# A last stage of sums: the last pair of lines and the residual summed by PE instead of DVE and GpSimd

## The chip, the core and the metric

The kernel runs on one core of a Trainium2 chip. The metric is the device time of one execution, in microseconds (us). A core has engines that run side by side and meet only at semaphores: TensorE (PE in the profile; PEld is its weight load), VectorE (DVE), ScalarE (ACT), GpSimd (POOL) and SyncE (SP, which here only issues transfers). 16 DMA engines serve the transfers of all queues.

## The reference, cut to what matters

A cross attention and a mixture of experts, each with a layernorm before and a residual after. x is (64, 64, 256), that is 4096 tokens of 256 numbers, all in fp32.

```
x = x + xattn(layernorm(x), ctx, ctx)        # 32 heads of 8, 8 key heads; the result is x1 in the kernel
h = layernorm(x)
probs = softmax(h @ gate_w)                  # 32 experts
w, sel = top_k(probs, 8);  w = w / sum(w)
for each chosen (token, expert):             # 8 per token, up to a capacity per expert
    out[token] += w * ((silu(h @ w_gate[e]) * (h @ w_up[e])) @ w_down[e])
x = x + out
```

So the last step is, for each token, a sum of eight rows of 256 numbers (one for each chosen expert, zero where the capacity cut it) and of its row of x1.

## The kernel before, in words

The work has three stages, in this order. The first handles 32 tiles of 128 tokens: attention, x1 (kept in the on-chip memory SBUF as `x1`, 128 partitions x 32 x 256), routing, and scattering each token's row into a table in device memory, sorted by expert. It also fills `parts`, a device array with 8 rows per token, with zeros. The second stage (`frame_b` on each engine, 144 frames of two tiles of 128 rows) loads rows by expert, computes gate, up and down projections, and POOL scatters the weighted results into `parts` with indirect transfers (line 553).

The change lies in the third stage, which has 32 steps, one for each 128 tokens; I call a step a line. SP waits until all scatters have landed, and then loads line n of `parts` (1 MB: 128 partitions x 8 rows x 256) into one of eight buffers `part` (lines 490 to 496); for n of 8 and more it first waits for `totals` to reach n - 7, which says that the buffer's former line has been summed up. DVE sums in halves (lines 997 to 1011): rows 0 to 3 plus rows 4 to 7 (1024 columns, line 1001, counts `fours`), the first two of these plus the second two (512 columns, line 1005, `pairs`), and the last pair into a tile `total` (256 columns, line 1011, `totals`). In the n-th turn of its loop DVE does the first sum of line n, the second of line n - 1 and the third of line n - 2. There are four `total` tiles, and DVE waits for `finished` before it takes one again. POOL adds the line of x1 (lines 560 to 566; the profile gives line 565) into a quarter of one of two `done` tiles, which hold four lines each, and counts `finished`. ACT waits for four finished lines and issues their store to the output (0.5 MB, line 703); its landing counts `out_done`, for which POOL waits before it writes a `done` tile again. At the end SP waits for all `out_done`, each engine drains (the profile gives line 154 to these drains and the last semaphores), and all meet.

The order on each engine is the order of the program; nothing is planned. Each engine works through its own code, and the loops of the last stage are written out.

`ident` is the 128x128 identity in fp32; `bank(n)` is one of the eight banks of PSUM, 128 partitions x 512 fp32. Banks 0 to 3 hold in stage two `x_t_p` and `gu_p` and have no work in stage three.

Of the kernel before, what the change touches and what calls it, by code (L numbers as in the profile page):

```python
# [24 lines left out]
ALU = mybir.AluOpType  # L25
# [3 lines left out]
P = 128  # L29
B, S, E = 64, 64, 256  # L30
KV, G, D = 8, 4, 8
T = B * S
NT = T // P
# [74 lines left out]
def run_frames(eng, frame, ring, first, loop_from, loop_to, last, unroll=4):  # L108


    assert (loop_to - loop_from) % unroll == 0 and unroll % ring == 0
    for n in range(first, loop_from):
        frame(Step(n // ring, n % ring, ring))
    with eng.Fori(0, (loop_to - loop_from) // unroll) as i:
        for k in range(unroll):
            n = loop_from + k
            frame(Step(i * (unroll // ring) + n // ring, n % ring, ring))
    for n in range(loop_to, last + 1):
        frame(Step(n // ring, n % ring, ring))


def due(value):


    return not isinstance(value, int) or value > 0


def at_most(value, most):

    return min(value, most) if isinstance(value, int) else value  # L130
# [10 lines left out]
def settle(eng, turns):  # L141


    eng.sem_inc(turns, 1)


def build(nc, x, ctx_in, gate_w, w_gate, w_up, w_down, const, out):
# [6 lines left out]
    with ExitStack() as stack:  # L154
        def sem(name):
            return stack.enter_context(nc.semaphore(name))

        def sems(name, n):
            return [sem(f"{name}{i}") for i in range(n)]

        def allocate(where):
            def sb(name, shape, dt=F32):
                return where.enter_context(nc.sbuf_tensor(name, shape, dt))
            return sb


        sb = allocate(stack)
# [9 lines left out]
        x1 = sb("x1", [P, NT * E])  # L177
# [7 lines left out]
        def cc(name):  # L185
            return con[:, CONST_COLS[name]]
        ident = cc("ident")
# [3 lines left out]
        sb = allocate(phase_a)  # L191
# [52 lines left out]
        sb = allocate(phase_b)  # L244
# [13 lines left out]
        sb = allocate(phase_c)  # L258
        NPART = 8
        CR = 4  # L260
        part = [sb(f"part{i}", [P, K * E]) for i in range(NPART)]
        total = [sb(f"total{i}", [P, E]) for i in range(4)]
        done = [sb(f"done{i}", [P, CR, E]) for i in range(2)]
        phase_c.close()

# [2 lines left out]
        def bank(n, k=1):  # L268
            return psum[:, n:n + k, :].rearrange("p k c -> p (k c)")
# [11 lines left out]
        gu_p = [bank(2), bank(3)]  # L281
        h_t_p = [bank(4), bank(7)]
        y_p = [bank(5), bank(6)]

# [111 lines left out]
        pairs = sem("pairs")  # L398
        totals = sem("totals")
        finished = sem("finished")  # L400
        out_done = sems("out_done", 2)
# [98 lines left out]
        @block.gpsimd  # L500
        def _(pool):
            turns = pool_turns
            pool.memset(zeros[:, :], 0.0).then_inc(pool_ready, 1)
            pool.memset(half[:, :], -0.5).then_inc(pool_ready, 1)
            pool.wait_ge(consts_made, 11)
            pool.memset(pad_row[:, 0:ROW - 1], 0.0).then_inc(pool_ready, 1)
            pool.wait_ge(pool_ready, 3)

            def frame(s):
                t = s.pair  # L510

                def send(u, first, last):

                    for k in range(first, last):
                        pool.indirect_dma_start(out=table[:, :],  # L515
                                                out_offset=bass.IndirectOffsetOnAxis(ap=slot[u.r][:, k:k + 1], axis=0),
                                                in_=row[u.r][:, :], in_offset=None).then_inc(sent[u.r], 16)

                sent_first = K if isinstance(t.q, int) and t.n >= NT else K // 2
                if s.at(-4).within(NT):  # L520
                    u = s.at(-4)
                    pool.wait_ge(slots_made, u.n + 1)
                    pool.wait_ge(row_weighted, u.n + 1)
                    pool.wait_ge(row_named, u.n + 1)
                    pool.wait_ge(row_normed, u.n + 1)
                    settle(pool, turns)
                    send(u, 0, sent_first)
                lo = 0 if t.at(-1).within(NT) else 1
                hi = 2 if t.at(2).within(NT) else 1
                if lo < hi:  # L530
                    pool.wait_ge(var_made, t.n + 3)
                    if due(t.n + 2):
                        pool.wait_ge(shift_made, t.n + 2)
                    if due(t.n - 1):
                        pool.wait_ge(row_normed, t.n - 1)
                    if due(at_most(t.n + 2, NT)):
                        pool.wait_ge(q_normed, at_most(t.n + 2, NT))
                    pool.tensor_tensor(rstd[:, lo:hi], var_eps[:, lo:hi], half[:, lo:hi],
                                       ALU.pow).then_inc(rstd_made, 1)
                if s.at(-4).within(NT):  # L540
                    send(s.at(-4), sent_first, K)
            run_frames(pool, frame, 4, -2, 4, 28, NT + 3)

            pool.wait_ge(zero_out, 16 * NT)

            def send_parts(s):
                pool.wait_ge(y_copied, s.n + 1)
                pool.wait_ge(targets_made, s.n + 1)  # L550
                settle(pool, turns)
                for i in range(2):
                    pool.indirect_dma_start(out=parts[:, :],  # L553
                                            out_offset=bass.IndirectOffsetOnAxis(ap=targets[s.r][:, i:i + 1], axis=0),
                                            in_=y[s.slot(4)][:, i, :], in_offset=None, bounds_check=T * K - 1,
                                            oob_is_err=False).then_inc(put[2 * s.slot(4) + i], 16)
            run_frames(pool, send_parts, 8, 0, 8, NS - 8, NS - 1, unroll=16)


            for n in range(NT):  # L560
                g = n // CR
                pool.wait_ge(totals, n + 1)
                if n % CR == 0 and g >= 2:
                    pool.wait_ge(out_done[g % 2], 16 * (g // 2))
                pool.tensor_tensor(done[g % 2][:, n % CR, :], total[n % 4][:, :], x1[:, n * E:(n + 1) * E],
                                   ALU.add).then_inc(finished, 1)

        @block.scalar
        def _(act):
            turns = act_turns  # L570
# [127 lines left out]


            final = outf.rearrange("(g i p) e -> g p i e", p=P, i=CR)  # L700
            for g in range(NT // CR):
                act.wait_ge(finished, CR * (g + 1))
                act.dma_start(final[g], done[g % 2][:, :, :]).then_inc(out_done[g % 2], 16)

        @block.vector
        def _(dve):
# [287 lines left out]
            run_frames(dve, frame_b, 8, -1, 8, NS - 8, NS, unroll=16)  # L994


            for n in range(NT + 2):
                if n < NT:
                    a = part[n % NPART]
                    dve.wait_ge(part_in[n % NPART], 16 * (n // NPART + 1))  # L1000
                    dve.tensor_tensor(a[:, 0:4 * E], a[:, 0:4 * E], a[:, 4 * E:8 * E], ALU.add).then_inc(fours, 1)  # L1001
                if 0 <= n - 1 < NT:
                    a = part[(n - 1) % NPART]
                    dve.wait_ge(fours, n)
                    dve.tensor_tensor(a[:, 0:2 * E], a[:, 0:2 * E], a[:, 2 * E:4 * E], ALU.add).then_inc(pairs, 1)  # L1005
                if 0 <= n - 2:
                    a = part[(n - 2) % NPART]
                    dve.wait_ge(pairs, n - 1)
                    if n - 2 >= 4:
                        dve.wait_ge(finished, n - 5)  # L1010
                    dve.tensor_tensor(total[(n - 2) % 4][:, :], a[:, 0:E], a[:, E:2 * E], ALU.add).then_inc(totals, 1)  # L1011

        @block.tensor
        def _(pe):
# [158 lines left out]
            run_frames(pe, frame_b, 8, -1, 8, NS - 8, NS + 1, unroll=16)  # L1173


# [14 lines left out]
```

## Time and profile before

| | |
|---|---|
| median of 3 runs | 1005.36 us (998.66 to 1006.79) |
| the profiled execution | 1001.78 us, its span 999.9 us |
| mean granted TensorE clock | 0.853 of full |
| busy, share of the span | PE 76%, DVE 59%, ACT 52%, POOL 60% |

The span is the time from the first to the last instruction; the profiled execution's time has 1.88 us more around it. The rows below come from the page of this execution (its parts are numbered), and from questions to its trace. In a row with a line number, the engine and operation follow, then the tiles written and read ("out<-in"), then a count, busy time and the mean duration of one in ns; what stands behind the bar "idle before" is the time in which the engine stood idle just before these instructions, and what ended the wait.

### The profile page before, as it was taken

Reading aid. Unit: us, or ns where it says so; the run is one execution under the profiler, and the core shown is the slowest. Engines: PE = TensorE matmul, PEld = TensorE weight load, DVE = VectorE, ACT = ScalarE, POOL = GpSimd, SP = SyncE. Lnnn points to the kernel's source line nnn. Section 1 sums busy time; section 2 is a strip of 40 time slices with the busy share of each in tenths; the row PEclk is TensorE's granted clock in tenths of the full one; section 3 lists DMA queues with packets and bytes.
Section 4 is the critical chain, followed back from the end, with each engine's and each line's share of the span. In section 5 each row is a group of like instructions: output and inputs, shape, how many; then the busy total and the mean of one; then the engine's idle time right before and its main releaser. Section 6 shows DMA issues by size and latency. Waiting matters only on the chain.

```text
span 999.9 us, 25313 instructions
## 1 busy us (share of the span) xinstructions
PE 762.5 (76%) x6318; PEld 700.5 (70%) x6319; DVE 591.9 (59%) x2350; ACT 518.4 (52%) x1155; POOL 602.7 (60%) x618
## 2 busy tenths in 40 slices
PE   4888988888987888421999999999999999960000
PEld 4877887887886877410999989898999999950000
DVE  4777777777777777440444444444444435427996
ACT  5667667667667666100555655555555555530000
POOL 1026667667667676772466667676766676763543
PEclk9989778779779789655999999999999999985555
DMA  4457767677777687368565666566666666619995
GB/s 123 139 168 236 234 234 240 228 229 239 234 233 239 230 259 245 115 168 221 168 198 179 203 190 197 178 200 189 196 188 197 188 183 195 197 31 423 421 421 236
DMA packets 142586, 214.70 MB, mean 215 GB/s; under 512 B 49058, under 2 KB 105644, under 8 KB 138416
## 3 DMA queue, kind: packets, MB, share of 16 engines
q1 hardware_dynamic: 109872, 134.79, 42.8%
q0 software_dynamic: 26112, 72.53, 20.2%
q10 hardware_dynamic: 6528, 6.63, 2.2%
q14 instruction: 57, 0.47, 0.2%
q8 instruction: 17, 0.28, 0.1%
HBM read 98.61 MB, written 119.44 MB: 218 GB/s over the span
## 4 chain that ended last, share of the span: by engine, by line
PE 41%; DMA 9%; DVE 3%; issue 2%; ACTq 1%; POOL 1%; SPq 0%; ACT 0%; POOLq 0%; DVEq 0%
PE psum L1153 19%; PE psum L1163 12%; DMA part<-parts 7%; PE psum L1142 6%; PE psum L1171 3%; DMA table<-pad_row 2%; ACTq L668 1%; DVE part L1005 1%; DVE part L1001 1%; DVE total L1011 0%; POOL table L515 0%; DMA rows<-table 0%; ACTq L135 0%; POOL parts L553 0%; PE psum L1107 0%
## 5 line engine op out<-in xcount | busy, mean ns | idle before, releaser
L553 POOL DMA_INDIRECT parts<-y,targets x288 | 283.7, 985 | 155.8 <-issue 109.0
L515 POOL DMA_INDIRECT table<-row,slot x256 | 251.3, 982 | 88.1 <-issue 84.8
L1153 PE MATMUL psum<-w_gu,x_t 128*128 x1152 | 213.0, 328 | 0.0
L982 DVE SCALAR_TENSOR_TENSOR inner<-gated,weight,psum 128x96 f32<-128x96 f32 x288 | 77.5, 311 | 189.8 <-ACT gated L682 189.8
L1153 PEld LDWEIGHTS psum<-w_gu,x_t 128*128 128x128 f32 x1152 | 184.9, 191 | 0.3
L1163 PE MATMUL psum<-w_dn,h_t 96*128 x576 | 148.4, 379 | 1.9 <-ACT h_t L695 1.9
L690 ACT COPY y<-psum 128x512 f32<-128x512 f32 x144 | 84.4, 586 | 83.8 <-PE psum L1163 81.3
L1142 PE MATMUL psum<-con,rows 128*128 128x128 f32 x576 | 88.1, 276 | 35.2 <-DMA rows<-table 32.1
L1163 PEld LDWEIGHTS psum<-w_dn,h_t 96*128 96x128 f32 x576 | 105.3, 190 | 10.3 <-issue 2.4
L676 ACT COPY x_t<-psum 128x512 f32<-128x512 f32 x144 | 85.4, 593 | 47.0 <-PE psum L1142 46.5
L1032 PE MATMUL psum<-k_t,q_t 128*128 128x256 f32 x512 | 95.5, 341 | 0.0
L1043 PE MATMUL psum<-con,s_sub 128*128 128x128 f32 x512 | 89.5, 332 | 6.2 <-DVE s_sub L742 5.4
L1142 PEld LDWEIGHTS psum<-con,rows 128*128 128x128 f32 x576 | 66.9, 142 | 38.5 <-issue 37.0
L682 ACT ACTIVATE gated<-psum 128x192 f32<-128x192 f32 x144 | 47.5, 330 | 87.2 <-PE psum L1153 87.2
L956 DVE SCALAR_TENSOR_TENSOR weights<-con,expert_of,rows 128x32 f32<-128x32 f32 x288 | 59.2, 245 | 52.3 <-DMA rows<-table 30.2
L581 ACT ACTIVATE probs<-psum 128x1024 f32<-128x1024 f32 x64 | 66.0, 1031 | 43.4 <-PE psum L1043 43.2
L1057 PE MATMUL psum<-v_t,probs 128*64 128x18 f32 x2048 | 81.2, 224 | 3.0 <-ACT probs L581 2.9
L1032 PEld LDWEIGHTS psum<-k_t,q_t 128*128 128x128 f32 x512 | 83.0, 239 | 0.1
L735 DVE TENSOR_REDUCE s_max<-psum 128x16 f32<-128x1024 f32 x64 | 78.0, 1219 | 7.0 <-PE psum L1032 5.8
L1043 PEld LDWEIGHTS psum<-con,s_sub 128*128 128x128 f32 x512 | 76.0, 179 | 8.6 <-DVE s_sub L742 7.8
L1057 PEld LDWEIGHTS psum<-v_t,probs 128*64 128x64 f32 x2048 | 74.6, 155 | 9.4 <-ACT probs L581 4.2
L742 DVE TENSOR_TENSOR s_sub<-psum,s_max 128x1024 f32<-128x1024 f32 x64 | 78.4, 1224 | 1.1
(107 smaller groups left out, 1080.4 us busy)
## 6 DMA issues: line engine op xcount, KB each, us to landing
rows<-table SPq DMA_DIRECT2D x288, 148.5 KB
parts<-zeros SPq DMA_DIRECT2D x32, 1024.0 KB
part<-parts SPq DMA_DIRECT2D x32, 1024.0 KB, 14.0
parts<-y,targets POOLq DMA_INDIRECT x288, 2.4
x_q<-x SPq DMA_DIRECT2D x32, 128.0 KB
x_r<-x SPq DMA_DIRECT2D x32, 128.0 KB
table<-row,slot POOLq DMA_INDIRECT x256
out<-done ACTq DMA_DIRECT2D x8, 512.0 KB, 14.4
```

Of the source, the lines that this page charges most:

```text
L515: pool.indirect_dma_start(out=table[:, :], out_offset=bass.IndirectOffsetOnAxis(ap=slot[u.r][:, k:k + 1], axis=0), in_=row[u.r][:, :], in_ ...
L553: pool.indirect_dma_start(out=parts[:, :], out_offset=bass.IndirectOffsetOnAxis(ap=targets[s.r][:, i:i + 1], axis=0), in_=y[s.slot(4)][:, ...
L676: act.copy(x_t[f.slot(2)][:, :, :, :].rearrange("p i c t -> p (i c t)"), x_t_p[f.slot(2)]).then_inc(x_copied, 1)
L690: act.copy(y[b.slot(4)][:, :, :].rearrange("p i e -> p (i e)"), y_p[b.slot(2)]).then_inc(y_copied, 1)
L735: dve.tensor_reduce(s_max[u][:, :], scores_p[u].rearrange("p (x t) -> p x t", t=S), AX.X, ALU.max).then_inc(max_made[u], 1)
L742: dve.tensor_tensor(s_sub[u][:, :, :], scores_p[u].rearrange("p (x t) -> p x t", t=S), s_max[u][:, :].unsqueeze(2).broadcast_to([P, 16, S] ...
L1032: last = pe.matmul(scores_p[u][:, 2 * P * n:2 * P * (n + 1)], q_t[s.r][:, 2 * jp + gp, S * b:S * b + P], k_t[s.r][:, 2 * jp + b, :, :].rea ...
L1043: last = pe.transpose(scores_p[u][:, n * P:(n + 1) * P], flat[:, n * P:(n + 1) * P], ident)
L1057: last = pe.matmul(out_p[S * b:S * b + S, h:h + 2, :].rearrange("p h c -> p (h c)"), probs[u][:, n, S * b:S * b + S], v_t[t.r][:, b, j, :] ...
L1142: last = pe.transpose(x_t_p[f.slot(2)][:, (2 * i + c) * P:(2 * i + c + 1) * P], rows[f.slot(4)][:, i, c * P:(c + 1) * P], ident)
L1153: last = pe.matmul(gu_p[s.slot(2)][:, 2 * I * i:2 * I * (i + 1)], x_t[s.slot(2)][:, i, c, :], w_gu[:, c, bass.ds(at * (2 * I), 2 * I)], st ...
L1163: last = pe.matmul(y_p[b.slot(2)][:, i * E:(i + 1) * E], h_t[b.slot(2)][:, i, :], w_dn[:, bass.ds(at * E, E)], start=True, stop=True)
```

## The change

POOL's loop of the last stage and the `total` tiles go. DVE keeps the first two sums. PE adds the two halves of a pair and the line of x1 in one PSUM bank with three fp32 matmuls against the identity; it starts a bank again once ACT has copied it (`finished`). ACT copies the sum from PSUM into `done`, after the wait for `out_done` that POOL had, and issues the stores as before.

```diff
-        total = [sb(f"total{i}", [P, E]) for i in range(4)]
...
+        total_p = [bank(n)[:, 0:E] for n in range(4)]
...
 # POOL
-            for n in range(NT):
-                g = n // CR
-                pool.wait_ge(totals, n + 1)
-                if n % CR == 0 and g >= 2:
-                    pool.wait_ge(out_done[g % 2], 16 * (g // 2))
-                pool.tensor_tensor(done[g % 2][:, n % CR, :], total[n % 4][:, :], x1[:, n * E:(n + 1) * E],
-                                   ALU.add).then_inc(finished, 1)
...
 # ACT
-            for g in range(NT // CR):
-                act.wait_ge(finished, CR * (g + 1))
-                act.dma_start(final[g], done[g % 2][:, :, :]).then_inc(out_done[g % 2], 16)
+            for n in range(NT):
+                g = n // CR
+                act.wait_ge(totals, n + 1)
+                if n % CR == 0 and g >= 2:
+                    act.wait_ge(out_done[g % 2], 16 * (g // 2))
+                act.copy(done[g % 2][:, n % CR, :], total_p[n % 4]).then_inc(finished, 1)
+                if n % CR == CR - 1:
+                    act.wait_ge(finished, n + 1)
+                    act.dma_start(final[g], done[g % 2][:, :, :]).then_inc(out_done[g % 2], 16)
...
 # DVE
-            for n in range(NT + 2):
+            for n in range(NT + 1):
...
-                if 0 <= n - 2:
-                    a = part[(n - 2) % NPART]
-                    dve.wait_ge(pairs, n - 1)
-                    if n - 2 >= 4:
-                        dve.wait_ge(finished, n - 5)
-                    dve.tensor_tensor(total[(n - 2) % 4][:, :], a[:, 0:E], a[:, E:2 * E], ALU.add).then_inc(totals, 1)
...
 # PE
+            for n in range(NT):
+                a = part[n % NPART]
+                pe.wait_ge(pairs, n + 1)
+                if n >= 4:
+                    pe.wait_ge(finished, n - 3)
+                pe.matmul(total_p[n % 4], ident, a[:, 0:E], start=True, stop=False)
+                pe.matmul(total_p[n % 4], ident, a[:, E:2 * E], start=False, stop=False)
+                pe.matmul(total_p[n % 4], ident, x1[:, n * E:(n + 1) * E], start=False, stop=True).then_inc(totals, 1)
```

## Rows read from the trace of the kernel before

**Rows 1.** The page: busy tenths in 40 slices of the span, DMA engines.

```profile
DMA  4457767677777687368565666566666666619995
```

**Rows 2.** Chain of waits, 880 to 1000 us: start, duration, what.

```profile
by line: DMA part<-parts 56.0%; issue 8.3%; DVE part L1005 7.5%; DVE part L1001 5.4%; PE psum L1153 3.3%; PE psum L1163 3.1%; DVE total L1011 3.0%; POOL parts L553 2.0%; DMA parts<-y,targets 1.7%; SPq L495 1.0%; POOL done L565 0.7%; POOLq L
...
897.72 0.34 SPq L495
...
973.46 14.09 DMA part<-parts
```

**Rows 3.** Stretches: length, busy per engine (instructions), PE clock, DMA share, GB/s.

```profile
900.00:920.00 20.00, 0.00 (x0) 0.00 (x0) 15.11 (x17) 0.00 (x0) 5.70 (x4) 0.50 1.01 425
...
960.00:980.00 20.00, 0.00 (x0) 0.00 (x0) 18.72 (x22) 0.00 (x0) 8.66 (x8) 0.50 1.02 423
980.00:987.00 7.00, 0.00 (x0) 0.00 (x0) 6.73 (x8) 0.00 (x0) 2.35 (x3) 0.50 1.01 409
988.00:993.00 5.00, 0.00 (x0) 0.00 (x0) 4.07 (x6) 0.00 (x0) 3.67 (x4) 0.50 0.01 3
```

**Rows 4.** DMA, 897 to 1000 us: total; issues by line, median us to landing.

```profile
DMA packets 8881, 37.76 MB, mean 367 GB/s; under 512 B 688, under 2 KB 4784, under 8 KB 4784
...
part<-parts SPq DMA_DIRECT2D x32, 1024.0 KB, 14.0
```

**Rows 5.** Waits of SP, 897 to 1000 us: total, times, longest.

```profile
SPq L495 <- DVE total L1011: 63.8, 24, 8.1
```

**Rows 6.** Groups by line and shape, 880 to 1000 us.

```profile
L1001 DVE TENSOR_TENSOR part<-part 128x1024 f32<-128x1024 f32 x32 | 42.0, 1313 | 21.8 <-DMA part<-parts 20.9
L565 POOL TENSOR_TENSOR done<-total,x 128x256 f32<-128x256 f32 x32 | 41.7, 1310 | 55.1 <-DVE total L1011 40.8 <-DMA out<-done 14.3
L1005 DVE TENSOR_TENSOR part<-part 128x512 f32<-128x512 f32 x32 | 31.8, 994 | 0.0
L1011 DVE TENSOR_TENSOR total<-part 128x256 f32<-128x256 f32 x32 | 14.7, 462 | 0.0
```

**Rows 7.** Instructions of DVE in order of time: start, duration, what.

```profile
932.03 0.68 DVE L1005 TENSOR_TENSOR part<-part 128x512 f32<-128x512 f32 x1
932.64 0.42 DVE L1011 TENSOR_TENSOR total<-part 128x256 f32<-128x256 f32 x1
```

**Rows 8.** The page: the costliest groups, line 1163 of stage two.

```profile
L1163 PE MATMUL psum<-w_dn,h_t 96*128 x576 | 148.4, 379 | 1.9 <-ACT h_t L695 1.9
```

**Rows 9.** Chain of waits, end of stage two.

```profile
881.31 0.86 PE psum L1163 x4
...
888.30 0.28 issue
```

**Rows 10.** Instructions of PE in order of time, beginning of stage two.

```profile
474.23 2.76 PE L1153 MATMUL psum<-w_gu,x_t 128*128 x8
```

**Rows 11.** Stretches, as in Rows 3: PE at either granted clock.

```profile
412.00:416.00 4.00, 2.42 (x36) 2.21 (x36) 1.53 (x8) 0.51 (x2) 3.09 (x4) 0.50 0.35 119
...
474.00:477.00 3.00, 3.00 (x12) 2.91 (x11) 0.04 (x1) 1.87 (x2) 0.00 (x0) 0.50 0.66 197
...
890.00:892.00 2.00, 1.11 (x4) 0.68 (x4) 0.00 (x0) 0.60 (x2) 1.39 (x3) 1.00 0.02 0
```

**Rows 12.** Groups by line and shape, 880 to 1000 us: copies of ACT.

```profile
L690 ACT COPY y<-psum 128x512 f32<-128x512 f32 x5 | 2.9, 585 | 4.5 <-PE psum L1163 4.5
...
L695 ACT COPY h_t<-psum 96x256 f32<-96x256 f32 x5 | 1.9, 371 | 0.0
```

**Rows 13.** Instructions in order of time, 990 to 1001 us: the last add, the last store.

```profile
991.81 1.52 POOL L565 TENSOR_TENSOR done<-total,x 128x256 f32<-128x256 f32 x2 [0.36 <-DVE total L1011]
993.36 0.38 ACTq L703 DMA_DIRECT2D out<-done  x1
```

**Rows 14.** Instructions of line 154 (the program's end): durations in ns, first and last start.

```profile
L154 POOLq DRAIN  x1: 7522/7522/7522, 992.1 to 992.1; - x1
...
L154 SPq DRAIN  x1: 7/7/7, 996.5 to 996.5; - x1
```

## The prediction

> **What bounds the kernel now.** The change touches only the last stage, so I read that stage alone. The page's slices show where it lies: from the 37th of the 40 slices on the DMA engines stand at 9, 9, 9 tenths, which they do nowhere else [rows 1]. The chain of waits from 880 us on is, for 56.0%, loads of `parts` into the `part` buffers: the first is issued at 897.72 us, and the last one lands at 973.46 + 14.09 = 987.55 us [rows 2]. PE has no work in this stage at all.
>
> DVE looks almost as full as the DMA engines, so the stretches have to separate the two. From 900 to 987 us DVE is busy 15.11, 18.72 (of 20) and 6.73 (of 7) us, but the DMA share is 1.01 or more in each stretch, at 409 to 425 GB/s [rows 3]. The bytes fit: 37.76 MB at the 423 GB/s of 960 to 980 us are 89.3 us, and 987.55 - 897.72 is 89.8. That is 2.79 us per line (32 lines), which I call the pace. A load lands 14.0 us after its issue [rows 4], so 14.0 / 2.79 = 5 of the 8 buffers are always in flight. If DVE were the limit, loaded buffers would wait for DVE and few would be in flight. SP's own waits say the same from the other side: it waits 63.8 us for `totals`, in 24 pieces [rows 5]; that is the ring turning round, and the queue still never runs dry.
>
> So the DMA engines bound 897.7 to 987.6 us. What is left is the end: the last line must be summed, written out and waited for.
>
> **The change part by part.**
>
> *DVE.* It loses 32 sums of 256 columns (14.7 us). The pair sums of 512 columns have a mean of 994 ns [rows 6], but one took 0.68 us while POOL rested, and the next operation started 0.61 us after it began [rows 7]. DVE's line falls from 1.31 + 0.99 + 0.46 = 2.76 to about 1.31 + 0.68 = 2.0 us. Up to 987.55 us this is worth nothing, for the DMA engines cover it; only at the end it shortens a path.
>
> *POOL.* It loses 32 adds, 41.7 us [rows 6], all beside the loads except the last ones. Its queue is then empty from the last scatter on.
>
> *The ring.* SP may issue the load of line n when `totals` of line n - 7 is counted, now by PE. Before, a buffer was free about 2 paces + 2.76 = 8.3 us after landing, because DVE does the last sum of line n two loads later. Now it is one pace + 2.0 + PE's sums (1.3 to 2.8 us, below) = 6.1 to 7.6 us. Buffers come back earlier, so the DMA engines stay full. The new wait of PE (`finished`, four lines back) has nothing behind it but the next line. ACT's wait for `out_done` holds up its own copies, as POOL's did (14.3 us, [rows 6]); four PSUM banks stand in for four `total` tiles, so that slack is as before.
>
> *PE.* Three fp32 matmuls per line, 256 columns each. The matmuls of line 1163 have as many columns, and two records each (x576 for 288 matmuls, [rows 8]): four records take 0.86 us in the chain at full clock [rows 9], so a line's six take 1.29 us. In this stage the granted clock is 0.50 [rows 3], which is 1.2 GHz. At that level eight records of 192 columns took 2.76 us [rows 10]; for 256 columns that is 2.76 / 8 x 256 / 192 = 0.46 us each, 2.76 us per line, 0.03 under the pace. Both ends are hidden up to 987.55 us. Which one holds at the end? Busy throughout from 474 us, PE was still at 0.50 until 477 us, but a stretch with 2.42 us busy of 4 stayed at 0.50, while one with 1.11 of 2, just after full work, stayed at 1.00 [rows 11]. At the low level PE would be busy nearly all the time, which speaks for a rise; at the high level it is busy 1.29 of 2.79, which speaks for a fall. Rows lie on both sides, so I take the middle and keep both ends.
>
> *ACT.* 32 copies of 256 columns from PSUM: the 96x256 copy took 371 ns, the 128x512 one 585 [rows 12]; I take 0.37. They lie beside the loads, except the last.
>
> *Instructions.* PE's straight code grows by some 96 matmuls. No row shows PE fetching code under full DMA. The nearest is DVE's code of 96 operations here: of its 21.8 us of idle time 20.9 are DMA [rows 6], so 0.9 us at most is anything else. I take 0 and keep 0.9.
>
> *The end, step by step.* Before: the load lands at 987.55; sums, then POOL's two last adds from 991.81 to 993.33; ACT issues the last store at 993.36 [rows 13]; SP, which waits for it to land, drains at 996.5. But the span does not end there. POOL's drain begins at 992.1 and takes 7.52 us, to 999.6; the last event of the span at 999.9 [rows 14]. So about 3.1 us at the end belong to POOL's drain, behind its last adds. After: POOL's last work is the scatters, and the first load at 897.72 waits for these, so its drain is over long before.
> - Last load 987.55, first sum of line 31 to 988.86 (1.31), pair sum of line 30 to 989.47 (0.61), of line 31 to 990.08.
> - PE, full clock: line 30 from 989.47 to 990.76, line 31 to 992.05, and 0.16 until the last record is out (a record spans 379 ns where one follows each 215): 992.2. 1.2 GHz: 2.76 per line, 995.15.
> - ACT's copy and its start: 0.42, so the store is issued at 992.6 or 995.6.
> - From issue to SP's drain 996.5 - 993.36 = 3.1 us; and 0.3 from the last drain to the end.
> That gives 996.1 or 999.0, against 999.9: a gain of 3.8 or 0.9 us, in the middle 2.4. One thing runs against it: with buffers done earlier, the store of the group before last shares more of the engines with the last loads. The engines fall silent at 988.0 (0.01 from 988 on, [rows 3]), so the last load can land at most 0.45 us later; I take 0.3. The sum is -2.1 us, between -3.8 and +0.5 (low clock, 0.45 and 0.9 added). The profiled execution took 1001.78 us (999.9 and 1.88 around it), so it would take 999.7. It is a run 3.6 us below the median of 1005.36; on that median the forecast is 1003.3.
>
> **The rivals.**
>
> *POOL's drain stays at the end* (it would be a wait for something else than POOL's own adds). For it: POOL had finished its adds 6 us before the drain ended [rows 13, 14]. Against: it begins beside POOL's last adds, and no other engine has work after SP's drain. Then 3.1 us of the gain are gone: +1.0, about 1006.4. Chance 0.15.
>
> *DVE was the bound, and taking POOL away frees it.* The pair sums would save 31.8 - 32 x 0.68 = 10.0 us, the removed sums 14.7: 24.7 us, about 980.7. For it: DVE's 18.72 of 20 us, and pair sums that take nearly twice as long beside POOL [rows 3, 6, 7]. Against: the DMA share of 1.01 and the five loads in flight. The Trainium skill, "SBUF — State Buffer", section "SBUF: two separate sides", says the port pair that VectorE and GpSimd share is an exclusive lock, so whoever starts second waits for the whole instruction. By that rule DVE should gain as this rival says; the trace agrees on the lock, but not that DVE is what the stage waits for. Chance 0.03.
>
> *PE becomes the bound at 1.2 GHz* (slower). It decides once a line takes PE more than 2.79 us, and 2.76 is close. A handover that is not hidden, at the 0.28 us that passed in the chain before PE started after ACT's copy [rows 9], makes 3.04 us. The first load would land 31 paces before the last, at 901.1, and its pair sum be done at 905.9 (a pace and 2.0 later); 32 lines then end at 1003.2, and the end (0.42 + 3.1 + 0.3) brings 1007.0: +7.1, about 1012.5, and twice that handover 1021. Against: a PE that is the bound never waits for the handover, and one that is always busy was given the full clock within this trace. Chance 0.05.
>
> **How the numbers follow.** The forecast, a small gain at the end, has 0.77; the drain has 0.15, a freed DVE 0.03, a slow PE 0.05. About 1%, 10 us, is what a measurement can tell from no change. Forecast and drain both lie within it: 0.92. Faster by more than 1%: 0.03; slower: 0.05. The runs before lie between 998.66 and 1006.79, so the range takes 998.66 - 2.1 = 996.6 at the low end and the drain's 1006.4 with the spread of 1.4 above the median, cut to 1007.5; the second and third rival stay outside.
>
> **What would show it.** Last load still landing at 987 to 988.5 us with the DMA share near 1.0: the bound is right. POOL's drain early and the span's end within 0.5 us of SP's drain: the gain is where I put it. Six PE records per line in 1.3 or 2.8 us, and the granted clock at 990 us, decide between the ends. Wrong: DMA share below 0.95 between 900 and 985 us, or loads that land in under 10 us, which would mean that PE, ACT or the ring is late; or a stage shorter by 10 us or more.

## The result, and the profile after

Over 22 runs each, the changed kernel took a median of 997.17 us against 1002.27 before: a ratio of 0.9945, with a 95% interval of 0.9925 to 0.9965. That is 5.5 us (3.5 to 7.5) less, about half a per cent. The ratio goes by the fast runs alone (those at most 1.5% above the fastest of their kernel), so it is not quite the ratio of the two medians. The profiled execution of the changed kernel has a span of 997.9 us, against 999.9 before.

Most of this stands at the very end. This is the chain of waits of the changed kernel from 985 us on (start, duration, what); it answers to the steps behind the last load [rows 2, 13].

```profile
973.30 15.96 DMA part<-parts
989.27 0.02 issue
989.29 1.23 DVE part L998
990.52 0.61 DVE part L1002
991.13 0.04 issue
991.18 0.70 PE psum L1172 x2
991.88 0.43 PE psum L1173 x2
992.31 0.43 PE psum L1174 x2
992.74 0.43 PE psum L1172 x2
993.17 0.43 PE psum L1173 x2
993.60 0.45 PE psum L1174 x2
994.05 0.02 issue
994.07 0.37 ACT done L697
```

Read it downwards: the last load lands at 989.27 us, DVE does the first sum of the last line and the pair sum of the line before it, PE the three matmuls of each of the last two lines (two records each), ACT copies. The store follows at 994.47. From the last landing to that store 5.2 us pass; before it was 993.36 - 987.55 = 5.8. So the sums became only 0.6 us faster. The rest is in the last instructions of the changed kernel (line 154, durations in ns, start), which answer to [rows 14]:

```profile
L154 POOLq DRAIN  x1: 8243/8243/8243, 895.7 to 895.7; - x1
L154 PEldq DRAIN  x1: 2293/2293/2293, 991.8 to 991.8; - x1
L154 ACTq DRAIN  x1: 153/153/153, 994.9 to 994.9; - x1
L154 SPq DRAIN  x1: 7/7/7, 997.6 to 997.6; - x1
```

POOL's drain now starts at 895.7 us, beside its last scatter, and is over at 903.9. SP drains at 997.6 and the span ends at 997.9. Before, the span went on for 3.4 us behind SP's drain, waiting for POOL's. From the last landing to the end: 12.35 us before, 8.6 after, 3.7 less.

What did not change is the long stretch ahead. Stretches of the changed kernel (length; busy time of PE, PEld, DVE, ACT and POOL, each with its number of instructions in brackets; PE clock; DMA share; GB/s), to be held against [rows 3]:

```profile
908.00:910.00 2.00, 1.78 (x4) 1.51 (x5) 1.35 (x3) 0.00 (x0) 0.00 (x0) 0.50 1.00 422
...
912.00:914.00 2.00, 1.76 (x8) 1.23 (x8) 1.34 (x3) 0.37 (x1) 0.00 (x0) 0.99 1.01 426
...
960.00:980.00 20.00, 10.94 (x42) 7.40 (x42) 13.33 (x15) 2.61 (x7) 0.00 (x0) 1.00 1.02 423
```

DVE's busy time from 960 to 980 us fell from 18.72 to 13.33 us, yet the DMA engines move the same 423 GB/s at the same full share. In this execution the granted clock goes from 0.50 to 1.00 (from 1.2 to 2.4 GHz) at about 912 us, after PE had worked from 908.2 us with hardly a pause, and then stays at 1.00 with PE busy 55% of the time. The groups of the changed kernel from 880 us on (count, busy, mean ns, idle before), which answer to [rows 6]:

```profile
L998 DVE TENSOR_TENSOR part<-part 128x1024 f32<-128x1024 f32 x32 | 39.2, 1225 | 44.9 <-DMA part<-parts 44.9
L1172 PE MATMUL psum<-part,con 128*128 128x256 f32 x64 | 23.1, 445 | 48.8 <-DVE part L1002 48.8
L1002 DVE TENSOR_TENSOR part<-part 128x512 f32<-128x512 f32 x32 | 21.8, 684 | 0.0
...
L697 ACT COPY done<-psum 128x256 f32<-128x256 f32 x32 | 11.9, 372 | 88.0 <-PE psum L1174 65.3 <-DMA out<-done 22.7
```

DVE now waits for every single load (44.9 us instead of 20.9), PE waits for DVE, ACT for PE: each engine has become faster than the one thing that feeds it.

### The profile page after: what moved, and what is told of

Its sections match the earlier page's. It is cut to its first block, busy times and chain, and to the rows that moved or that the text cites. A ratio compares the mean times of both kernels' runs of the same rounds, so it can differ in the third digit from the quotient of the medians.

```text
span 997.9 us, 25665 instructions
## 1 busy us (share of the span) xinstructions
PE 812.7 (81%) x6510; PEld 733.7 (74%) x6511; DVE 567.3 (57%) x2318; ACT 530.9 (53%) x1187; POOL 560.9 (56%) x586
## 4 chain that ended last, share of the span: by engine, by line
PE 40%; DMA 10%; issue 3%; DVE 2%; SPq 2%; POOL 1%; ACT 0%; DVEq 0%; POOLq 0%; ACTq 0%
PE psum L1144 18%; PE psum L1154 11%; DMA part<-parts 8%; PE psum L1133 6%; PE psum L1162 3%; DMA table<-pad_row 2%; SPq L467 1%; DVE part L998 1%; PE psum L1172 0%; DVE inner L979 0%; DVE part L1002 0%; SPq L135 0%; POOL parts L553 0%; PE psum L1174 0%; PE psum L1173 0%
## 5 line engine op out<-in xcount | busy, mean ns | idle before, releaser
L1034 PE MATMUL psum<-con,s_sub 128*128 128x128 f32 x512 | 87.3, 326 | 5.8 <-DVE s_sub L739 4.2
L1034 PEld LDWEIGHTS psum<-con,s_sub 128*128 128x128 f32 x512 | 73.8, 176 | 8.4 <-DVE s_sub L739 6.5
## 6 DMA issues: line engine op xcount, KB each, us to landing
part<-parts SPq DMA_DIRECT2D x32, 1024.0 KB, 15.9
```

What stands on the lines that cost most here:

```text
L1034: last = pe.transpose(scores_p[u][:, n * P:(n + 1) * P], flat[:, n * P:(n + 1) * P], ident)
```

## The experiments

The first load is issued at a different time in each execution, from 893.3 to 907.2 us, because the stages before it vary. So I compare the last stage by its own length: from the first load's issue to the end of the span, in one profiled execution each. The ratio is that of the times to the kernel before, timed beside it.

| kernel | last stage, us | ratio to before (95%) |
|---|---|---|
| before | 897.7 to 999.9: 102.2 | 1 |
| before, again | 896.4 to 997.9: 101.5 | 0.9995 (0.9964 to 1.0026) |
| changed | 898.9 to 997.9: 99.0 | 0.9945 (0.9925 to 0.9965) |
| changed, again | 900.6 to 999.7: 99.1 | 0.9974 (0.9942 to 1.0005) |
| before, DVE adds the last four lines | 898.5 to 997.3: 98.8 | 0.9980 (0.9959 to 1.0001) |
| changed, POOL adds once at the end | 896.7 to 999.3: 102.6 | 1.0009 (0.9986 to 1.0031) |
| changed, POOL only waits at the end | 899.6 to 1001.3: 101.7 | 1.0005 (0.9974 to 1.0035) |
| changed, PE twice | 900.0 to 1001.7: 101.7 | 1.0001 (0.9964 to 1.0037) |
| changed, POOL beside, in DVE's pauses | 895.4 to 994.5: 99.1 | 0.9958 (0.9921 to 0.9995) |
| changed, POOL beside, meeting DVE | 893.6 to 992.9: 99.3 | 0.9974 (0.9947 to 1.0000) |
| changed, shorter end | 893.3 to 989.8: 96.5 | 0.9919 (0.9891 to 0.9946) |
| before, half the loads | 907.2 to 1001.9: 94.7 | 0.9898 (0.9833 to 0.9964) |
| changed, half the loads | 901.8 to 968.3: 66.5 | 0.9605 (0.9533 to 0.9677) |

Split at the landing of the last load, the stage of the kernel before is 89.8 + 12.3 us, and 89.2 + 12.3 the second time; that of the changed kernel is 90.4 + 8.6, and 90.5 + 8.6. So the end became 3.7 us shorter in either pair and the loads took 0.6 to 1.3 us longer, which leaves 2.4 to 3.2 us for the stage.

**Is it POOL's drain, and is PE needed for it?** The kernel before, with the residual of the last four lines added by DVE:

```diff
-            for n in range(NT):                      # POOL
+            for n in range(NT - CR):
...
+                    if n - 2 >= NT - CR:             # DVE, behind the sum of line m = n - 2
...
+                        dve.tensor_tensor(done[(m // CR) % 2][:, m % CR, :], total[m % 4][:, :],
+                                          x1[:, m * E:(m + 1) * E], ALU.add).then_inc(finished, 1)
```

> The kernel before, but DVE does the residual add of the last four lines, so POOL's work ends some 10 us before the last store; PE has no work here. Theory A (the gain of the change lies behind the last load, most of it POOL's drain): from the landing of the last load to the end of the span it takes 8.3 to 9.0 us instead of 12.3; the time is 3 to 4 us below before. Rival B (the drain waits for something other than POOL's own work): POOL's drain still ends near the span's end, 12 us from the last landing, no gain. Rival C (the gain came from a freed DVE): no gain either, since DVE has more to do.

The last stage took 98.8 us, 3.4 less than before (2.7 less than before's second profile) and as short as that of the changed kernel, without any work of PE. From the last landing at 988.5 us to the end it was 8.8 us, within the 8.3 to 9.0 expected. Its last instructions:

```profile
L154 POOLq DRAIN  x1: 7058/7058/7058, 985.6 to 985.6; - x1
...
L154 SPq DRAIN  x1: 7/7/7, 997.1 to 997.1; - x1
```

POOL's drain is over at 992.7 us and SP's is the last. Rivals B and C fall: the drain goes where POOL's last work goes, and DVE with more to do costs the stage nothing. The ratio, 2 us less with an interval of 0 to 4, agrees but would not have settled it.

**The same in reverse: one add of POOL at the end of the changed kernel.**

```diff
+            for n in range(NT - 1, NT):              # POOL, behind the scatters
+                pool.wait_ge(totals, n + 1)
+                pool.tensor_tensor(zeros[:, 0:E], zeros[:, 0:E], zeros[:, E:2 * E], ALU.add)
```

> The changed kernel, and one add of 128x256 on POOL (on a scratch tile, nothing waits for it) once the last line is summed. Theory A: POOL's drain ends 6.3 us after this add, so the span is 3 to 4 us longer than that of the changed kernel and gets back to within 1 us of before; 11.5 to 12.5 us from the last landing to the end. Rival B: the drain's length has nothing to do with the add; under 1 us longer than the changed kernel.

```profile
L154 POOLq DRAIN  x1: 7045/7045/7045, 992.0 to 992.0; - x1
...
L154 SPq DRAIN  x1: 7/7/7, 995.6 to 995.6; - x1
```

The drain ends at 999.05 us, 3.5 us after SP's, and the stage is back at 102.6 us, with 12.1 us from the last landing to the end. One small add, for which nothing waits, costs 3.6 us.

**Is it the add or the drain itself?** The same without the add:

```diff
+            pool.wait_ge(totals, NT)                 # POOL, behind the scatters
```

> The changed kernel, and POOL waits for the last line's sum and then has nothing to do before its drain. Two forms of theory A: if the drain has a fixed length of some 6 us, whenever it begins, the span ends 11 to 11.5 us after the last landing, 2.5 to 3 us later than the changed kernel. If the 6 us are the writing out of POOL's adds, the drain is short here and the span ends 8.6 us after the last landing, like the changed kernel.

```profile
973.92 15.94 DMA part<-parts
```

```profile
L154 POOLq DRAIN  x1: 6277/6277/6277, 994.8 to 994.8; - x1
...
L154 SPq DRAIN  x1: 7/7/7, 998.2 to 998.2; - x1
```

The first fence is the last load, from the chain of waits; the second has the last instructions. POOL had done no work since its last scatter, some 97 us earlier, and its drain still took 6.28 us. The last load landed at 989.86 us, so 11.4 us passed to the end, as the first form of theory A had it. Before, the drain ended 999.6 - 993.3 = 6.3 us after POOL's last add: in these runs it lasts about 6.3 us behind whatever POOL did last. What POOL does in that time the profile doesn't show.

**What bounds the stage?** Both kernels with half of each line loaded; DVE's first sum adds this half to itself, so rows 4 to 7 are left out of the sums and these two kernels don't do all of the work.

```diff
-                sp.dma_start(part[n % NPART][:, :], parts[...].rearrange("(p k) e -> p (k e)", p=P)
+                sp.dma_start(part[n % NPART][:, 0:4 * E], parts[...].rearrange("(p k) e -> p (k e)", p=P)[:, 0:4 * E]
...
-                    dve.tensor_tensor(a[:, 0:4 * E], a[:, 0:4 * E], a[:, 4 * E:8 * E], ALU.add).then_inc(fours, 1)
+                    dve.tensor_tensor(a[:, 0:4 * E], a[:, 0:4 * E], a[:, 0:4 * E], ALU.add).then_inc(fours, 1)
```

> The kernel before, loading only the first half of each line (rows 0 to 3); DVE's first sum adds that half to itself, so all operations keep their shapes and the sums of rows 4 to 7 are left out. The transfers of the last stage fall from 37.8 to 21 MB, 50 us at 423 GB/s. Theory A (DMA bounds the stage, DVE is close behind with 2.76 us per line): the stage becomes DVE's, 88 us, so no more than 3 us are gained. If DVE had far more room than that, up to 28 us.

> The changed kernel with the same halved loads and the same sums left out. Theory A: the stage falls to DVE's new time per line, 1.23 + 0.68 = 1.9 us, 61 us instead of 90: 26 to 30 us below the changed kernel. Rival (PE bounds the changed stage): PE's time per line does not depend on the loads, so next to nothing is gained. Rival (DVE was and is the bound): next to nothing is gained.

Stretches with half the loads, first of the kernel before, then of the changed one:

```profile
940.00:960.00 20.00, 0.00 (x0) 0.00 (x0) 20.00 (x24) 0.00 (x0) 12.88 (x8) 0.50 0.81 253
```

```profile
920.00:940.00 20.00, 18.07 (x71) 12.42 (x71) 20.00 (x23) 3.71 (x11) 0.00 (x0) 1.00 1.03 397
940.00:960.00 20.00, 17.90 (x70) 11.94 (x69) 20.00 (x25) 4.53 (x13) 0.00 (x0) 1.00 0.87 332
```

With half the loads DVE is busy all of the time in both, and behind its second line it waits for no load any more, so it is the next bound behind the DMA engines. (In the changed kernel it is a close one: the DMA share is 1.03 and then 0.87, and PE is busy 18 of 20 us.) As the prediction's reading of the loads in flight had it, once DVE is the bound few loads are under way: they land after 5.1 us, which is two of DVE's 2.60 us, against five paces before. Before, that bound lay only 7.5 us away (102.2 to 94.7). I had allowed 3, from three mean durations that add up to 2.76 us per line; but an instruction starts up to 0.08 us before the one ahead of it is over, and here DVE starts a line every 2.60 us (984.40, 987.00), although each of its pair sums meets an add of POOL and takes 1.21 us. In the changed kernel the bound lies 32.5 us away (99.0 to 66.5), more than the 26 to 30 that I expected: there DVE starts a line every 1.74 us (944.09, 945.83), not 1.9. So the change does free DVE, by 32 x (2.60 - 1.74) = 27.5 us, about what lies between 94.7 and 66.5. With the full loads these are hidden, but for a part of the 0.6 us by which the sums at the end became faster.

**Does PE come near to being the bound?** The three matmuls of each line done twice, the first set overwritten:

```diff
+                pe.matmul(total_p[n % 4], ident, a[:, 0:E], start=True, stop=False)
+                pe.matmul(total_p[n % 4], ident, a[:, E:2 * E], start=False, stop=False)
+                pe.matmul(total_p[n % 4], ident, x1[:, n * E:(n + 1) * E], start=False, stop=True)
```

> The changed kernel, but PE does the three matmuls of a line twice (the first set is overwritten). At the full clock that is 2.58 us per line, still under the pace of 2.79. Theory A: only the end grows, by two lines of 1.29 us: 1.3 to 2.6 us slower than the changed kernel, last load at the same place. Rival (PE bounds the stage): 30 to 80 us slower.

```profile
940.00:960.00 20.00, 20.00 (x95) 17.60 (x94) 13.07 (x15) 2.14 (x6) 0.00 (x0) 1.00 1.02 420
```

```profile
986.77 0.67 PE psum L1172 x2
987.44 0.43 PE psum L1173 x2
```

The stage grew by 2.7 us, just above the range expected, with the DMA share still at 1.02 and the last load landing 90.5 us after the first was issued. The rows of the second fence are from its chain of waits: near the end the first matmul of a line takes 0.67 us and the other five 0.43 each. That makes 2.82 us per line, just over the pace of 2.79, not the 2.58 that I had, and from 972.7 us on the chain runs through PE alone. So twice PE's work is where PE begins to set the pace; the changed kernel is far from it.

**Does POOL's company cost anything?** The changed kernel with 24 adds of POOL on a scratch tile, started in one kernel by DVE's pair sums, in the other by the landing of the load.

```diff
+            for n in range(24):                      # POOL; first kernel
+                pool.wait_ge(pairs, n + 1)
...
+                pool.wait_ge(part_in[n % NPART], 16 * (n // NPART + 1))     # second kernel
...
+                pool.tensor_tensor(zeros[:, 0:E], zeros[:, 0:E], zeros[:, E:2 * E], ALU.add).then_inc(pool_ready, 1)
```

> The changed kernel, and POOL does an add of 128x256 on a scratch tile beside each of the lines 0 to 23, so that DVE and POOL meet again, but not at the end. Theory A: DVE's pair sums of these lines go back from 0.68 to 0.9 us or more, and the time stays within 1 us of the changed kernel. Rival (freeing DVE from POOL made the gain): three quarters of the gain of 5 us go away.

```profile
L1007 DVE TENSOR_TENSOR part<-part 128x512 f32<-128x512 f32 x32 | 21.8, 683 | 0.0
L562 POOL TENSOR_TENSOR zeros<-zeros 128x256 f32<-128x256 f32 x24 | 17.4, 723 | 57.4 <-DVE part L1007 57.4
```

This one missed its aim: the pair sums stayed at 683 ns. DVE pauses for the next load just after a pair sum, and POOL's add of 723 ns fell into that pause; they never met. So it says nothing on the rival. The second one:

> The changed kernel with POOL's scratch adds beside lines 0 to 23 again, but started by the landing of the load, at which DVE starts its first sum, so that the two meet. Theory A (DMA bounds the stage): DVE's first or pair sums of these lines become 0.3 to 0.6 us longer, the loads keep their pace of 2.8 us, and the last stage stays at 98.5 to 99.7 us. Rival (freeing DVE from POOL made the gain): 2 us or more of the stage's gain go away.

```profile
L562 POOL TENSOR_TENSOR zeros<-zeros 128x256 f32<-128x256 f32 x24 | 42.3, 1763 | 28.8 <-DMA part<-parts 28.8
L1003 DVE TENSOR_TENSOR part<-part 128x1024 f32<-128x1024 f32 x32 | 39.2, 1226 | 32.7 <-DMA part<-parts 31.8
L1007 DVE TENSOR_TENSOR part<-part 128x512 f32<-128x512 f32 x32 | 34.0, 1065 | 0.0
```

Now they meet: the same add takes POOL 1763 ns, and DVE's 32 pair sums have a mean of 1065 ns, which puts some 0.5 us on each of the 24 that meet an add. DVE is 12 us busier, and the stage takes 99.3 us. The rival's 2 us are not there; DVE waits less for loads (31.8 instead of 44.9 us) and that is all.

**The two kernels once more,** to see what a ratio is worth here.

> The changed kernel unaltered, to see how much of its 5 us lies in the last stage. From the first load's issue to the end of the span the last stage took 102.2 us before and 99.0 us in the changed kernel's profile, 3.2 us less. Theory A (all of the gain is at the end): the stage takes 98.5 to 99.5 us again, and the ratio comes out at 0.995 to 0.999. Rival (something earlier than the last stage became faster too): the ratio stays at 0.9945 or lower with the last stage at 99 us.

> The kernel before, unaltered, timed against itself: shows how far a ratio strays with no change at all. Expected within 0.997 to 1.003, and 101.7 to 102.7 us from the first load's issue to the end of the span.

The kernel before against itself gave 0.9995, and a last stage of 101.5 us, a little under the 101.7 expected. In that execution the end of the chain (from 980 us on) looks different:

```profile
by line: DVE part L1005 18.0%; issue 11.4%; DVE part L1001 10.2%; DVE total L1011 7.8%; POOL done L565 3.6%; POOLq L154 3.0%
```

It runs through DVE and no load: with 2.60 us per line at a pace of 2.79 DVE can fall a line behind and not catch up in time. It had just caught up when the last load landed (985.6 us), so the end took 12.3 us as before. The changed kernel gave 0.9974 this time with a stage of 99.1 us, as theory A had it; the interval (0.9942 to 1.0005) holds the rival's 0.9945 as well. The two ratios of the changed kernel, weighted by their intervals and taken as independent, make 0.9953 (0.9936 to 0.9970), 4.7 us (3.0 to 6.4) less. The stage's gain, 3.2 us in the first pair of profiles (99.0 against 102.2) and 2.4 in the second (99.1 against 101.5), lies at the low end of this or just below.

**A shorter end.** DVE does the pair sum of a line at once, PE starts with the residual, and the last group goes out as three lines and one:

```diff
-            for n in range(NT + 1):                  # DVE
+            for n in range(NT):                      # first sum and pair sum of line n in one turn
...
+                pe.matmul(total_p[n % 4], ident, x1[:, n * E:(n + 1) * E], start=True, stop=False)
+                pe.wait_ge(pairs, n + 1)
+                pe.matmul(total_p[n % 4], ident, a[:, 0:E], start=False, stop=False)
+                pe.matmul(total_p[n % 4], ident, a[:, E:2 * E], start=False, stop=True).then_inc(totals, 1)
...
+                if n == NT - 2:                      # ACT
+                    act.dma_start(final[g][:, 0:CR - 1, :], done[g % 2][:, 0:CR - 1, :]).then_inc(out_done[g % 2], 16)
...
```

> The changed kernel with a shorter end: DVE does the pair sum of line n right after its first sum, PE starts a line with the residual (which waits for nothing), and the last group is stored as three lines and one. Theory A: 6.4 to 7.0 us from the last landing to the end instead of 8.6, so 1.6 to 2.2 us below the changed kernel, 5 to 6 below before. A theory that puts the gain of the change into the stretch before the last load expects no more than 0.5 us from this.

```profile
983.99 0.02 issue
984.01 1.24 DVE part L1004
985.25 0.02 issue
985.27 0.70 DVE part L1006
985.97 0.04 issue
986.01 0.70 PE psum L1179 x2
986.71 0.45 PE psum L1180 x2
987.16 0.02 issue
987.18 0.37 ACT done L697
```

One line's work is left behind the last load instead of two. From the landing at 983.99 to the end at 989.8 it took 5.8 us, less than the 6.4 to 7.0 expected; the stage is 2.5 us shorter than that of the changed kernel, and 5.7 than before. The three edits were made together, but the rows part them: from the landing to the last store's issue (987.59 us) it took 3.6 us instead of 5.2, which is the shorter sums, and from there to the end 2.2 instead of 3.4, which is the smaller last store. At 0.9919 it has the lowest ratio of the kernels that do all of the work.

## Why the prediction was right, and where it was off

**The bound: right.** The last load landed at 989.27, 90.4 us after the first was issued, against 89.8 before; the DMA share stayed at 1.0. The halved loads show that the freed DVE time is real and hidden. The rival that made a 24.7 us gain of it falls by them and by the run in which POOL meets DVE. The Trainium skill, "SBUF — State Buffer", section "SBUF: two separate sides", calls the port pair of VectorE and GpSimd an exclusive lock; that run agrees, with 1763 ns for the add that meets DVE against 723 ns alone.

**POOL's drain: right, and the larger part.** Its 3.1 us went as worked out. The rival that it stays fell by three runs: take POOL's late work away elsewhere and the time goes, give POOL one add or only a wait and it comes back.

**The end, step by step: right but for the clock.** From the last landing to ACT's copy all durations lay within 0.1 us of mine, except that PE's first matmul behind a wait takes 0.70 us, not 0.43. From issue to SP's drain it was 3.1 us, and 0.3 from there to the end. The term that was mis-sized is PE's clock at the end. I took the middle between both levels, because rows of before lay on both sides; PE rose to 1.00 at 912 us and had it at the end. It can fall in between, as in the second profile of the changed kernel:

```profile
940.00:960.00 20.00, 13.95 (x44) 9.40 (x45) 12.79 (x14) 2.61 (x7) 0.00 (x0) 0.83 1.02 423
```

Such a fall shows in four of the seven profiles that have the full loads and PE's matmuls once; each was over by 961 us, and in all seven the end had 1.00. That the end always meets the full clock is not shown. With the full clock my own sum gives a gain of 3.8 us, less 0.3 for the loads. Measured: 3.7 less at the end, 0.6 to 1.3 more up to the last landing, 2.4 to 3.2 less in the stage.

**The loads: the sign right, the size not.** Buffers came back earlier (a load is under way for 15.9 us instead of 14.0), and the last load landed 0.6 us later where I took 0.3 and allowed 0.45 at most; against the second profile of before it is 1.2 to 1.3. The cause that I gave, the store before the last, fits: it was issued 4.4 us before the last landing, against 2.1 before (984.86 and 985.4 us). No run shows it by itself.

**The rest of the measured gain.** I forecast -2.1 us and the time fell by 5.5 (3.5 to 7.5), so the forecast lies outside this interval; it lies inside that of the second timing, 2.6 us (0.5 more to 5.8 less). The last stage holds 2.4 to 3.2. That something ahead of it became faster as well is not shown: three other kernels with a stage of 98.8 to 99.3 us gave ratios of 0.9958 to 0.9980. Over all nine timings, other than before against itself, of kernels that do all of the work, what the ratio gives and what the stage gives (against 101.8, the mean of the two profiles of before) differ by -1.0 to 2.8 us, 0.5 on average, and the 2.7 of the first timing is among the largest. That speaks for scatter, as the stages ahead differ by more than 10 us from one profile to the next; a gain of a microsecond there stays open.

**Where it was luck.** The measured 997.17 us lies in the range of 996.6 to 1007.5, but 6.1 us below the 1003.3 of the forecast. 3.1 of these come from the base: over 22 runs the kernel before had a median of 1002.27, not the 1005.36 of three. The range held because it was as wide as the spread of before's runs; the profiles, and not this time, show the mechanism.

**PE as the bound: did not happen.** A line takes PE 0.70 + 0.43 + 0.43 = 1.56 us at the full clock, and only doubled does it reach the pace.

## What to carry to other kernels

Read the last instructions of every engine, not only the last useful one: an engine's end can cost more than its work, and here moving the last few adds off GpSimd made the stage as short as moving all of them to TensorE did. Where transfers fill a stage, speeding up the engines behind them is worth only what is left after the last landing; halve the transfers once to see how far away the next bound is. And compare a stage by its own length in the profiles when the stages around it scatter more than the effect.

## What the runs showed of the hardware

GpSimd's drain at the program's end took 6.28 us when GpSimd had only waited, and ended 6.2 to 6.3 us after its last work before, after, and in the two runs that moved or added its last add, while ScalarE's took 0.15 us and SyncE's 0.007. One add of 128x256 fp32 took GpSimd 0.72 us alone and 1.76 us beside a VectorE sum. An fp32 matmul of 256 columns against the identity took 0.43 us in a stream at the full clock, and 0.70 us as the first one behind a wait. TensorE's granted clock was 0.50 (1.2 GHz) when this work began and rose to 1.00 (2.4 GHz) 3.8 us after its first matmul in the changed kernel's profile, 6.2 us after it with PE's work done twice. With 10.94 us busy of 20 it stayed at 1.00 in the changed kernel's first profile, and fell for a few microseconds in the second.
